# Rows of generated-weight chunks dealt out over the ways of a load, in two halves of 64 partitions, on 8 cores

## What was changed

A chunk was loaded by two transfers, one of the even rows and one of the odd rows. Now the two transfers take rows 0 to 63 and rows 64 to 127. Each transfer reads its 64 rows in the order w, w+16, w+32, w+48 for w from 0 to 15, and partition 4w+j holds row 16j+w of its half. Each piece of the last chunk is also loaded as two such halves, where it was one transfer. cond and norm are read in the same order, so the sums over the rows stay the same; the first half of `cond_norm` is loaded at the front of the queue, the second half behind x. On VectorE, the clearing of `cond_blocks` stays at the front, and the placing of cond in it comes later, behind the low parts of the up weights.

```diff
+WAYS = 16
-PARTS = 2
+            def by_way(rows):
+
+                return rows.rearrange("(j w) s p -> w j s p", w=WAYS)
+
+            def by_way_2d(rows):
+                return rows.rearrange("(j w) n -> w j n", w=WAYS)
+
             def load_chunk(c):
                 slot = c % SLOTS
                 if c >= SLOTS:
                     sp.wait_ge(portion_made, c - SLOTS + 1)
                 if c < CHUNKS - 1:
-                    for part in range(PARTS):
-                        rows = slice(part, P, PARTS)
-                        sp.dma_start(chunk[rows, slot], gen_w[c][rows]).then_inc(chunk_here[slot], 16)
+                    for k in range(K):
+                        rows = slice(k * C, (k + 1) * C)
+                        sp.dma_start(chunk[rows, slot], by_way(gen_w[c][rows])).then_inc(chunk_here[slot], 16)
                     return
                 for (first, steps), here in zip(LAST_PIECES, last_here):
                     piece = slice(first, first + steps)
-                    sp.dma_start(chunk[:, slot, piece, :], gen_w[c][:, piece, :]).then_inc(here, 16)
-
-            sp.dma_start(cond_norm_sb[:], cond_norm).then_inc(cond_norm_in, 16)
+                    for k in range(K):
+                        rows = slice(k * C, (k + 1) * C)
+                        sp.dma_start(chunk[rows, slot, piece, :], by_way(gen_w[c][rows, piece, :])).then_inc(here, 16)
+
+            sp.dma_start(cond_norm_sb[0:C], by_way_2d(cond_norm[0:C])).then_inc(cond_norm_in, 16)
             load_up(0)
             sp.dma_start(x_in[:], x_rows).then_inc(x_here, 16)
+            sp.dma_start(cond_norm_sb[C:P], by_way_2d(cond_norm[C:P])).then_inc(cond_again_in, 16)
             sp.dma_start(up_bias_row[:], up_bias).then_inc(up_bias_in, 16)
...
             def place_cond():
-                dve.memset(cond_blocks[:], 0.0).then_inc(cond_cleared, 1)
                 dve.wait_ge(cond_norm_in, 16)
+                dve.wait_ge(cond_again_in, 16)
                 dve.wait_ge(cond_cleared, 1)
...
             dve.memset(dense[:], 1.0).then_inc(dense_made, 1)
-            place_cond()
+            dve.memset(cond_blocks[:], 0.0).then_inc(cond_cleared, 1)
             make_scale()
...
             for n, k in LOW_ON_VECTOR[1:]:
                 low_up_block(dve, n, k, up_lo_vector)
+            place_cond()
             gate(0, 0)
...
                 if c < CHUNKS - 1:
-                    pe.wait_ge(chunk_here[slot], 16 * PARTS * (c // SLOTS + 1))
+                    pe.wait_ge(chunk_here[slot], 16 * K * (c // SLOTS + 1))
                 else:
-                    pe.wait_ge(last_here[LAST_PIECES.index((first, steps))], 16)
+                    pe.wait_ge(last_here[LAST_PIECES.index((first, steps))], 16 * K)
```

More of the change, by code:

```diff
@@ L129, in build @@
         down_ps, up_ps = [banks[0], bank_y], [*banks[1:4], bank_t32]
-        cond_norm_in, x_here, down_in, shared_in, up_bias_in = (
-            sem(n) for n in ("cond_norm_in", "x_here", "down_in", "shared_in", "up_bias_in"))
+        cond_norm_in, cond_again_in, x_here, down_in, shared_in, up_bias_in = (
+            sem(n) for n in ("cond_norm_in", "cond_again_in", "x_here", "down_in", "shared_in", "up_bias_in"))
         up_in = [sem(f"up_in{n}") for n in range(PIECES)]
```

## The computation

```python
# x: (64, 64, 256)   cond: (64, 64)
scale = cond @ norm_w.T + 1.0
ms = jnp.mean(x * x, axis=-1, keepdims=True)
h = x * (scale[:, None, :] * jax.lax.rsqrt(ms + 1e-6))
val, gate = jnp.split(h @ up_w.T, 2, axis=-1)
h = val * jax.nn.gelu(gate, approximate=False)
x = act_quant(h) @ weight_quant(down_w).T + x
# adapter, DIM 256, BN 128, H 64
dWd = ((cond @ Wdd.T + bdd) * 0.1).reshape(B, BN, D)   # Wdd: (BN*DIM, H)
dWu = ((cond @ Wdu.T + bdu) * 0.1).reshape(B, D, BN)   # Wdu: (DIM*BN, H)
down = jax.nn.relu(jnp.einsum('bld,bnd->bln', x, Wd + dWd) + bd)
out = x + jnp.einsum('bln,bdn->bld', down, Wu + dWu) + bu
```

## Where the time went without the edit

| | |
|---|---|
| median of 3 runs | 75.12 us (74.65 to 76.02) |
| the profiled execution | 75.06 us, its span 73.3 us |
| TensorE busy | 65.0 us (89%) |
| VectorE, ScalarE, GpSimd busy | 44.9, 29.9, 22.4 us |
| the queue of loads | 21.64 MB, 91.5% of 16 engines' span |
| mean rate over the span | 296 GB/s |

### Profiler output for the unedited kernel

One profiled execution on the slowest core, in us unless ns is written; L12 is line 12 of the kernel. 1 busy time (PEld: TensorE's weight loads), 2 busy tenths in 40 slices (PEclk: granted clock), 3 DMA queues, 4 the chain that ended last, 5 costly groups with the idle time before them and its releaser, 6 DMA issues.

```text
span 73.3 us, 1380 instructions; the slowest of 8 cores (72.8 to 73.3 us)
## 1 busy us (share of the span) xinstructions
PE 65.0 (89%) x496; PEld 41.8 (57%) x497; DVE 44.9 (61%) x88; ACT 29.9 (41%) x52; POOL 22.4 (31%) x48
## 2 busy tenths in 40 slices
PE   2999999999999998999999998999999588938830
PEld 2899966683886581856748345755775047103520
DVE  2103089899965963659999686966461841366730
ACT  5206569990365289598833076703202000000000
POOL 5102583870006013040260400459930404000410
PEclk9999999999999999999999999999999999999999
DMA  0979999999899999999999999999999999998502
GB/s 7 314 157 300 304 309 284 340 322 320 269 347 367 326 362 340 371 322 331 304 335 326 326 385 358 322 340 335 335 349 313 349 349 326 311 202 330 195 7 69
DMA packets 4569, 21.73 MB, mean 296 GB/s; under 512 B 721, under 2 KB 1234, under 8 KB 2514
## 3 DMA queue, kind: packets, MB, share of 16 engines
q1 hardware_dynamic: 4562, 21.64, 91.5%
HBM read 21.11 MB, written 0.52 MB: 295 GB/s over the span
## 4 chain that ended last, share of the span: by engine, by line
PE 55%; DMA 23%; DVE 7%; ACT 6%; issue 3%; SPq 1%; DVEq 0%
DMA chunk<-in_gen_w 23%; PE bank L565 11%; PE bank L668 9%; PE bank L567 9%; PE bank L566 9%; PE bank_g L615 8%; ACT down_size L349 3%; PE bank L592 3%; PE bank_t L581 2%; ACT hid L319 2%; DVE peak L420 2%; SPq L211 1%; PE bank_y L675 1%; ACT gelu L299 1%; DVE quant L434 1%
## 5 line engine op out<-in xcount | busy, mean ns | idle before, releaser
L192 POOL TENSOR_TENSOR w<-columns,base 128x256 f32<-128x256 f32 (+2 forms) x13 | 11.1, 855 | 39.1 <-DVE columns L475 25.8
L615 PE MATMUL bank_g<-chunk,cond_blocks 128*32 128x512 f32 (+1 forms) x128 | 16.2, 584 | 2.4 <-DMA chunk<-in_gen_w 2.4
L475 DVE STREAM_TRANSPOSE columns<-bank_g 128x512 f32<-128x512 f32 x15 | 10.7, 712 | 9.0 <-PE bank_g L615 8.8
L565 PE MATMUL bank<-up_hi,h_lo 128*128 128x512 f32 x32 | 13.3, 415 | 0.2
L567 PE MATMUL bank<-up_hi,h_hi 128*128 128x512 f32 x32 | 12.6, 392 | 0.0
L566 PE MATMUL bank<-up_lo,h_hi 128*128 128x512 f32 x32 | 12.5, 390 | 0.0
L299 ACT ACTIVATE gelu<-bank,rms 128x512 f32<-128x512 f32 x8 | 5.5, 688 | 7.7 <-PE bank L567 7.6
L565 PEld LDWEIGHTS bank<-up_hi,h_lo 128*128 128x128 f32 x32 | 6.0, 188 | 4.0 <-issue 1.6
L668 PE MATMUL bank<-dense 128*128 128x128 bf16 x60 | 6.7, 312 | 1.5 <-DVE dense L486 1.5
L412 DVE TENSOR_TENSOR hid<-gelu,bank 128x512 f32<-128x512 f32 x8 | 5.5, 686 | 4.1 <-ACT gelu L299 2.7
L668 PEld LDWEIGHTS bank<-dense 128*128 128x128 bf16 x60 | 6.2, 149 | 1.5 <-DVE dense L486 1.5
(11 more groups left out here) (82 smaller groups left out, 74.8 us busy)
## 6 DMA issues: line engine op xcount, KB each, us to landing
chunk<-in_gen_w SPq DMA_DIRECT2D x31, 512.0 KB, 18.7
up_raw<-in_up_w SPq DMA_DIRECT2D x4, 512.0 KB, 8.3
down_raw<-in_down_w SPq DMA_DIRECT2D x1, 1024.0 KB, 17.2
shared_sb<-in_shared_rows SPq DMA_DIRECT2D x1, 512.5 KB, 14.7
x_in<-in_x_rows SPq DMA_DIRECT2D x1, 512.0 KB, 6.2
chunk<-in_gen_w SPq DMA_DIRECT2D x2, 256.0 KB, 16.9
out<-out_sb SPq DMA_DIRECT2D x1, 256.0 KB, 4.1
cond_norm_sb<-in_cond_norm SPq DMA_DIRECT2D x1, 132.0 KB, 2.2
```

Source lines behind the costliest of these rows:

```text
L192: engine.tensor_tensor(w1[:, matrix, :, :, cols], made.rearrange("p n (k b) -> p b k n", k=K), shared, ALU.add).then_inc(placed, 1)
L475: dve.transpose(columns[:, q % COPIES, cols], portion_ps[q][:, cols]).then_inc(portion_turned, 1)
L565: pe.matmul(bank[:], lo, up_hi[:, piece, k, :], start=(k == 0), stop=False)
L615: last = pe.matmul(portion_ps[q][own, 0:steps * TILE], cond_blocks[:], chunk[:, slot, first:first + steps, own], start=True, stop=True, ti ...
```

## On the chip

Slower: a run takes 30.9% more time than it did.

| | before | after |
|---|---|---|
| median | 75.01 us (74.65 to 76.16, 6 runs) | 98.39 us (97.58 to 99.18, 6 runs) |
| ratio | | 1.309, 95% interval 1.302 to 1.316: slower |
| spans of the eight cores, profiled execution | 72.8 to 73.3 us | 92.2 to 97.4 us |
| queue of loads | 21.64 MB, 91.5% of 16 engines' span | 21.64 MB, 94.3% |
| TensorE busy | 65.0 us (89%) | 72.1 us (74%) |

The bytes are the same, and the DMA engines are as busy as before. They move them more slowly. A "way" in this document is one of the 16 DMA engines of a core, which share out each transfer. A program on all eight cores has executions in which the cores of one die run some per cent longer, so every ratio here leaves them out, and for kernels with none or one undisturbed execution only the median and the range of all are given.

A forecast was written before the change was run, and what follows sets the result against it. The prediction took the transfer stream to bound the kernel: 75.1 us less a 0.6 us gain in chunk transfer rate, with small parts adding about nothing, gave 74.5 us, range 72.3 to 76.7.

The forecast's parts named there:

- The transfer stream bounds the kernel: Whole load queue: the last chain waits 16.88 us for a chunk, then about 4.7 us follow in the 73.3 us span.
- The sum is a matter of rate: Chunk loads: no byte is removed, so 16.8 MB at the mean 339 GB/s take 49.5 us.
- the bound of the rate: Chunk loads: between 352 GB/s (47.7 us, 1.8 us less) and 325 GB/s (51.6 us, 2.1 us more).
- the forecast gain of 0.6 us: Chunk loads: a gain taken off 75.1 us, giving 74.5 us.
- The third of the better case: Chunk loads: 0.6 us taken as gain, a third of the 1.8 us saved if every stretch ran as the better one.
- strongest case for a slower kernel: Chunk loads: all ways write the same 64 partitions in step and share the path, 77.2 us; slower by over 2%: 0.22.
- the ways stood 64 KB apart in memory before: Chunk reads: ways stood 64 KB apart before the change; neighbouring rows are read side by side after it.
- The small parts: Last chunk's three more issues (up to 0.65 us each, hidden) and cond's later placing (two operations, 0.23 us each): about nothing.

## Afterwards

### Why the prediction was wrong

**The main cause.** The chunk transfers slowed from about 340 to about 225 GB/s with the DMA engines fully busy in both kernels. 16.8 MB of chunks take 49.5 us at 339 GB/s and 74.3 us at 226, which is 24.8 us more; the kernel went from 75.0 to 98.4 us, 23.4 more. Two parts of the change cause this, and each by itself costs most of it or more. The kernel before, changed only to fill partitions 0 to 63 and then 64 to 127 with the rows read as before, took 103.8 us at 226 GB/s. The changed kernel, with its transfers still given as 16 ways of 4 rows but even and odd partitions written as before, took 94.5 us at about 250 GB/s. With both undone and all the rest of the change kept, it took 76.0 us at 338 GB/s. The two costs do not add up, which fits one limit behind both; the runs do not show that it is one.

**What is limited.** Each core has 16 DMA engines, here called ways. One packet of 8 KB took 309 ns at the median in every fast kernel and 485 to 574 ns in the slow ones, with all 16 ways busy in each. So a way is slowed while it moves data. The order of the rows in memory does not settle how much: with even and odd partitions filled, ways that each read every sixteenth row (94.5 us) and ways that each read four neighbouring rows, 64 KB apart (93.9 us), cost the same, and reading one run of 64 rows in plain order costs nothing (76.0 us). The explanation that fits all runs but one is that in the slow kernels several ways write into the same part of the on-chip memory's entrance at once. It is argued and not seen in a trace. The Trainium skill, SBUF — State Buffer, section on Door 1 and the DMA port swizzle, says that partitions 0 to 63 reach only 8 of 16 ports, and that 1 MiB to them measured 196 GB/s against 328 for all 128 partitions. The runs here agree in kind, 226 against 346 GB/s from 40 to 50 us. The Trainium skill, same page and section, puts the most that 8 ports carry at about 218 GB/s. The eight cores of the changed kernel had 223 to 244 from 30 to 60 us, so here the measurement decides: either 8 ports carry somewhat more, or more than 8 were in use part of the time.

**For the form of 16 ways of 4 rows this is inferred, not shown.** The trace does not say which way writes which partition. If a way takes one group of four rows, it writes 8 neighbouring partitions, every second one. The Trainium skill, DMA: Bandwidth & Descriptors, section The descriptor swizzle, says that the hardware splits a 128-partition transfer so that each way writes one port of its own, in two groups of four neighbouring partitions. The 340 GB/s with one transfer of all 128 partitions for each chunk fits that. That the nested form loses this assignment is the simplest reading of 94.5 and 93.9 us. It is also compatible with their spread: in one execution of the kernel that gives its chunks as 16 ways of 4 rows and fills even and odd partitions, the cores had spans from 78.7 to 89.2 us and rates from 310 down to 253 GB/s with the same program, as if it depended on how the ways happen to stand against each other. That the form and not the order does it rests on two orders that cost the same; the plain order given as 16 x 4 was not run. The run that does not fit cleanly loaded partitions 32 to 95 and the two rims apart. A count of reachable ports alone gave 86 us for it, and its median was 103, while in its profiled execution seven cores had spans of 87.5 to 91.5 us and one 104.6.

**Step by step.**
- "The transfer stream bounds the kernel" held. The last piece landed at 93.2 us instead of 68.6, and the rest behind it took 4.2 us, where it took 4.7. The reading under it, that the DMA engines are 99% to 104% busy in every stretch from 10 to 66 us, was wrong for one stretch: from 15 to 20 us they were 94% busy.
- "The sum is a matter of rate" held, and so did counting 16.8 MB.
- The step that failed is the bound of the rate. It was taken from the best and the poorest ten microseconds of the kernel before, 352 and 325 GB/s. But in both stretches the chunks came by the same kind of transfer, plain lists of even and odd rows spread over all partitions. Their spread says how much such a transfer varies; it says nothing of another kind. The real rate, 219 to 226 GB/s in the stretches from 30 to 80 us, lay far outside, and the forecast gain of 0.6 us became a loss of 23.4. The third of the better case that was taken as gain had no row behind it.
- The prediction's strongest case for a slower kernel named the halves, with all ways writing into the same 64 partitions, and gave that 77.2 us. The run with the halves alone (103.8 us) bears out that they cost; that the ways share a path there is argued above. It used the same wrong bound, and even this 77.2 lay outside the stated range of 72.3 to 76.7. If half of the entrance is shared, the natural estimate is half of what 16 ways could do. An estimate made afterwards from the packets of the kernel before: 16 x 8192 bytes in 309 ns are 424 GB/s, half of it 212 GB/s, and 16.8 MB take 79 us at that, which gives about 105 us.
- That the dealing (giving each 64 rows as 16 ways of 4) could cost by itself was not seen. Only its effect on the order of reading was weighed, and that effect was not found: with even and odd partitions written, the kernel took 94.5 us with it and 93.9 without. The trace names no ways, so that the ways stood 64 KB apart in memory before, as the prediction put it, is shown by no run.
- The small parts (cond in two loads and placed late, three more issues) were forecast at nothing. With the halves and the dealing undone they measured a ratio of 1.013 (1.000 to 1.025), about 1 us. In that kernel 108 GB/s passed from 2 to 4 us where 287 did before, the first product with x began at 9.7 us instead of 8.9, and the last chunk landed at 69.62 us instead of 68.59. Which of cond's two transfers or the further issues does it was not separated.

### What to carry to other kernels

In a kernel that is bound by its loads, the partitions and the form of a transfer are part of its cost: keep every large load over all 128 partitions, whole (340 GB/s) or as even and odd rows (325 to 352), and not as two halves of 64 (226). A rearranged source that changes a plain list of rows into a nested one can cost nearly as much even when it moves the same rows (about 250 GB/s), so measure it apart from the order that it was made for. When a forecast rests on a rate, take its range from transfers of the new kind, and not from the fluctuation of the old kind. The time of one packet (8 KB in 309 ns at the median) says what a way can do when it is not slowed.

### What the runs showed of the hardware that was not expected

- The DMA share in the profile was 1.01 to 1.03 at 219 to 226 GB/s, as it was 1.02 at 346: a full share says that packets are in flight, not that they move at full speed. The time of one packet (307 against 482 ns) tells the two apart.
- Chunks given as 16 x 4 rows took 93.9 and 94.5 us, where 64 rows to the same 64 even or odd partitions as a plain list took 76.0.
- On top of the halves, dealing did no harm: 98.4 us with it and 103.8 without, though the second also loads the last chunk otherwise and leaves cond as it was.
- With the waits for the slow loads TensorE fell to the lower clock, 0.50 from 70 to 80 us, where it was at 1.00 in every stretch before. No cost of that shows: the transfers went on at 224 GB/s, and behind the last landing 4.2 us followed instead of 4.7.
